# Mix pass of a chained attention kernel: probabilities divided before their transposes, lengths by column groups, work moved between engines

## What was changed

In the mix pass the row sums are taken on VectorE after the exponential, inverted, and multiplied into the probabilities on GpSimd before they are transposed. The values are then used as the projection gives them, each head writes its output transposed into a 32-row group of one bank, and a single copy gives the input of the output projection. The bias of the values is folded into the output bias in the prologue. The first-row energies are computed with the queries as 32-wide weights and the keys as 128 moving columns, four column groups in one bank, and counted along the row. The normalisations move from VectorE to ScalarE, with a negated mean and a small product on GpSimd; the residual additions and bias additions move to GpSimd. The operand `w_cross` is filled up from 5 to 128 rows with zeros. All four step lists and all bank assignments are new; of these only a few lines are shown.

```diff
-    "mix": ("mix_in", "mix_att", L3_HEADS, L3_HD, 64),
+    "mix": ("mix_in", "mix_att", L3_HEADS, L3_HD, 32),
...
     "pe": """
...
+        ctx_in.x1T@3 self_att.causal.01@2 ctx_att.back.0@4 self_att.scores.01@2 self_att.scores.02@2
+        self_att.scores.00@2 self_att.scores.03@2 ctx_att.values.11@4 ctx_att.values.13@4 mix_att.turn.03@6
+        mix_in.k@5 ctx_att.back.1@4 mix_att.turn.02@6 ctx_in.q@3 pair.ncT@5 self_att.causal.10@2 mix_att.values.02@6
...
     "dve": """
...
+        mix_att.centre.03@6 mix_att.centre.02@6 mix_att.max.01@6 mix_att.centre.00@6 mix_att.centre.01@6
+        mix_att.sum.03@6 self_in.spread@2 mix_att.recip.03@6 pair.lnNstats@5 pair.lnNaggr@5 ctx_in.amax@3
...
-        w_cross = sb("w_cross", [5, D])
+        w_cross = sb("w_cross", [128, D])
...
-        vp3 = sb("vp3", [128, G, L3_HEADS, 64])
-        q0 = {p: sb("q0_" + p, [128, DH * G, 8]) for p in ("self", "ctx")}
-        nz = {p: sb("nz_" + p, [128, G * L0_HEADS], BF16) for p in ("self", "ctx")}
+        vp3 = sb("vp3", [128, G, D])
+        fc2_bk = sb("fc2_bk", [128, G, D])
+        q0 = {p: sb("q0_" + p, [128, DH * G, 32]) for p in ("self", "ctx")}
+        nz = {p: sb("nz_" + p, [128, S]) for p in ("self", "ctx")}
+        counts = {p: sb("counts_" + p, [128, 1]) for p in ("self", "ctx")}
+        counts_b = {p: sb("counts_b_" + p, [128, G * L0_HEADS], BF16) for p in ("self", "ctx")}
+        head_at = sb("head_at", [128, G * L0_HEADS])
+        den = [sb(f"den{r}", [128, 4]) for r in range(4)]
+        inv = [sb(f"inv{r}", [128, 4]) for r in range(4)]
...
+                for a in range(DH):
+                    for b in range(G):
+                        at = 32 * (G * a + b)
+                        nc.vector.tensor_copy(head_at[at:at + 32, b * 16:(b + 1) * 16].rearrange("p (r m c) -> p m r c", m=DH, c=2)[:, a],
+                                              ident[at:at + 32, at:at + 8].rearrange("p (r c) -> p r c", c=2))
...
+                dve.wait_ge(turned_b, 1)
+                nc.vector.tensor_copy(v3_turned[:, 0, :], pbank[6][:, 0:D]).then_inc(turned_b, 1)
+                dve.wait_ge(turned_b, 3)
+                nc.vector.tensor_tensor(rows["o_b"][:], rows["o_b"][:], pbank[7][:, 0:D], ALU.add)
...
-                        for w in latest(free, u_att["act"].done(f"exp.{b}{r}", g)):
+                        for w in latest(free, u_att["pool"].done(f"part.{b}{r}", g) if p == "mix" else u_att["act"].done(f"exp.{b}{r}", g)):
...
                         if p == "mix":
+
+                            t = banks.of("mix_att.out.0")
                             for c in range(G):
-                                t = banks.of(f"{att}.out.{c}")
                                 for a in range(DH):
-                                    last = nc.tensor.matmul(t[a * 64:(a + 1) * 64, r * 128:(r + 1) * 128], VP[p][:, c, DH * r + a, :],
+                                    at, n = (DH * r + a) % 4 * 32, r // 2 * W + c * S
+                                    last = nc.tensor.matmul(t[at:at + 32, n:n + S], vp3[:, c, (DH * r + a) * 32:(DH * r + a + 1) * 32],
                                                             src[:, c * DH + a, :], start=True, stop=True)
...
-                        for b in range(G):
-                            for a in range(DH):
-                                out = t[:, b * 16:(b + 1) * 16].rearrange("p (r m c) -> p m r c", m=DH, c=2)[:, a]
-                                last = nc.tensor.matmul(out, KT[p][:, a, b * S:(b + 1) * S],
-                                                        q0[p][:, a * G + b, :].rearrange("p (r c) -> p r c", c=2), start=True, stop=True)
+                        for a in range(DH):
+                            for b in range(G):
+                                at = 32 * (G * a + b)
+                                last = nc.tensor.matmul(t[at:at + 32, 0:S], q0[p][:, a * G + b, :], KT[p][:, a, b * S:(b + 1) * S], start=True, stop=True)
...
-                        nc.tensor.matmul(t[:, 0:G * L0_HEADS], ones_b[:], nz[p][:], start=True, stop=True)\
+                        nc.tensor.matmul(t[:, 0:G * L0_HEADS], ones_b[:], counts_b[p][:], start=True, stop=True)\
...
-                    mix_out={**{f"back.{b}": back("mix", "mix_out", b) for b in range(G)},
-                             "attT": turned("mix_out", "attT", nat["ATT"], lambda g: mix_out["dve"].done("norm.", g)),
-                             "o": project("mix_out", "o", proj_natural, "o3", trn["ATTT"], mix_out["dve"], "obias", lambda g: mix_out["act"].done("attT", g)),
-                             "h6T": turned("mix_out", "h6T", nat["H6"], lambda g: mix_out["dve"].done("ln6", g)), "u": u}), "pe")
+                    mix_out={"o": project("mix_out", "o", proj_natural, "o3", trn["ATTT"], mix_out["dve"], "res", lambda g: mix_out["act"].done("attT", g)),
+                             "h6T": turned("mix_out", "h6T", nat["H6"], lambda g: mix_out["act"].done("ln6", g)), "u": u}), "pe")
...
+                def attT(g):
+                    for w in latest(mix_out["pe"].before("o", g), mix_att["pe"].done("values.", g)):
+                        act.wait_ge(*w)
+                    nc.scalar.activation(flat(trn["ATTT"]), banks.of("mix_att.out.0")[:, :], ACT.Copy).then_inc(*mix_out["act"].mark("attT"))
...
+                def norm(key, unit, src, dst, frees):
+
+                    st = steps[unit]
+
+                    def go(g):
+                        for w in latest(*(who.before(what, g) for who, what in frees), st["pool"].done(key + "nmr", g)):
+                            act.wait_ge(*w)
+                        for b in range(G):
+                            last = nc.scalar.activation(dst[:, b, :], src[:, b, :], ACT.Identity, bias=nmr[key][:, b:b + 1],
+                                                        scale=rs[key][:, b:b + 1])
+                        last.then_inc(*st["act"].mark(key))
+                    return {key: go}
...
+                def v3(g):
+
+                    for w in latest(mix_att["pe"].before("values.", g), mix_in["pe"].done("v", g)):
+                        act.wait_ge(*w)
+                    nc.scalar.activation(flat(vp3), banks.of("mix_in.v")[:, :], ACT.Copy).then_inc(*mix_in["act"].mark("v"))
...
+                        nc.vector.tensor_scalar(nmean[key][:], mv[key][:, :, 0], -1.0, None, ALU.mult)
                         nc.vector.tensor_scalar(ve[key][:], mv[key][:, :, 1], EPS, None, ALU.add)\
                             .then_inc(*st["dve"].mark(key + "ve"))
-
-                    def apply(g):
-                        for w in latest(*(who.before(what, g) for who, what in frees)):
-                            dve.wait_ge(*w)
-                        for w in latest(st["pool"].done(key + "pow", g)):
-                            dve.wait_ge(*w)
-                        for b in range(G):
-                            last = nc.vector.tensor_scalar(dst[:, b, :], src[:, b, :], mv[key][:, b, 0:1], rs[key][:, b:b + 1],
-                                                           ALU.subtract, ALU.mult)
-                        last.then_inc(*st["dve"].mark(key))
...
+                def sums(r):
+
+
+                    def total(g):
+                        for w in latest(mix_att["pool"].before(f"part.0{r}", g), mix_att["act"].done(f"exp.0{r}", g)):
+                            dve.wait_ge(*w)
+                        nc.vector.tensor_reduce(den[r][:], probs.of(f"mix_att.centre.0{r}")[:], AX, ALU.add).then_inc(*mix_att["dve"].mark(f"sum.0{r}"))
+
+                    def recip_(g):
+                        for w in latest(mix_att["dve"].done(f"sum.0{r}", g), mix_att["pool"].before(f"part.0{r}", g)):
+                            dve.wait_ge(*w)
+                        nc.vector.reciprocal(inv[r][:], den[r][:]).then_inc(*mix_att["dve"].mark(f"recip.0{r}"))
+                    return {f"sum.0{r}": total, f"recip.0{r}": recip_}
...
+                    def count(g):
+                        for w in latest(st["dve"].before("spread", g), st["dve"].done("nz", g)):
+                            dve.wait_ge(*w)
+                        nc.vector.tensor_reduce(counts[p][:], nz[p][:], AX, ALU.add).then_inc(*st["dve"].mark("count"))
+
+                    def spread(g):
+                        for w in latest(st["pe"].before("len", g), st["dve"].done("count", g)):
+                            dve.wait_ge(*w)
+                        nc.vector.tensor_scalar(counts_b[p][:], head_at[:], counts[p][:], None, ALU.mult).then_inc(*st["dve"].mark("spread"))
...
-                def bias(g):
-                    for w in latest(pair["dve"].before("lnF", g), ffn["pe"].done("fc2", g)):
-                        dve.wait_ge(*w)
-                    nc.vector.tensor_tensor(nat["X3"][:], banks.of("ffn.fc2")[:, :].rearrange("p (b d) -> p b d", b=G),
-                                            rows["fc2_b"][:].unsqueeze(1).to_broadcast([128, G, D]), ALU.add)\
```

(107 more changed lines are left out.)

252 lines of the change are left out of this document (124 added, 128 removed).

## The computation

```python
# L0: causal self-attention (16 heads of 16), cross-attention to ctx, feed-forward
lengths = jnp.sum(energy[:, :, 0, :] != 0, axis=-1)           # counts the first query row of each head
energy = jnp.where(cols >= lengths[:, :, None, None], -jnp.inf, energy)
score = softmax(energy / sqrt(dk)); out = einsum('bhst,bhtk->bhsk', score, V) * m
x1 = layernorm(x + z, ln1_g, ln1_b)                           # and ln2 and ln3 likewise
# L1: single-head attention of layernorm(x) on layernorm(ctx), an inner width of 4, self-attention
h = gelu(attended @ fc1_w.T + fc1_b); cross = h @ fc2_w.T + fc2_b
out = norm_F + gamma2 * (cross + gamma1 * self_attended)
# L2: x + softmax(x @ ctx.T) @ ctx
# L3 ("mix"): 8 heads of 32, then a recurrence over the 128 positions
x = residual + mha(layernorm(x), layernorm(ctx), W_qkv, b_qkv, W_o, b_o)
U = (layernorm(x) @ W_in.T + b_in) @ Bmat
s = silu(s @ A.T) + u_t                                       # for each position
out = x + s @ Cmat + program_probs.mean(1) @ W_prog.T + b_prog
```

## The kernel as it stood

| What | Value |
| --- | --- |
| time, median of 3 | 4470.65 us (4469.39 to 4470.91) |
| the profiled execution's own time | 4469.49 us |
| its span | 4467.7 us |
| TensorE busy | 4269.0 us, 96% |
| TensorE weight loads busy | 3576.6 us, 80% |
| VectorE busy | 3766.1 us, 84% |
| ScalarE busy | 2742.3 us, 61% |
| GpSimd busy | 2125.0 us, 48% |
| TensorE's share of the chain that ended last | 92% |
| a 128x512 row maximum on VectorE (L1083) | 679 ns |
| a 128x512 product on GpSimd (L1356) | 1281 ns |

### Its profile

How to read it: one execution, slowest core, us unless ns; L and a number is a source line. 1 busy time by engine, 2 the same in 40 slices (tenths; PEclk the granted TensorE clock), 3 DMA queues, 4 the chain that set the end, 5 groups by cost and what they waited for, 6 DMA issues and landing times.

```text
span 4467.7 us, 111509 instructions
## 1 busy us (share of the span) xinstructions
PE 4269.0 (96%) x38182; PEld 3576.6 (80%) x38309; DVE 3766.1 (84%) x10020; ACT 2742.3 (61%) x5761; POOL 2125.0 (48%) x2084
## 2 busy tenths in 40 slices
PE   1899999999999999999999999999999999999859
PEld 1678888888888888888888888888888888888745
DVE  2579988898999899889898989899889988998734
ACT  0466666666666666666666666666666666666522
POOL 0244454455445544554455445544554455445424
PEclk9899999999999999999999999999999999999979
DMA  4001010000101000101010101010101010000037
GB/s 99 18 20 31 19 31 29 22 27 29 31 19 30 29 31 19 31 29 31 19 31 28 31 19 31 29 31 19 31 29 31 19 31 29 29 21 26 19 92 264
DMA packets 127574, 159.95 MB, mean 36 GB/s; under 512 B 23925, under 2 KB 114362, under 8 KB 122618
## 3 DMA queue, kind: packets, MB, share of 16 engines
q1 hardware_dynamic: 127034, 152.93, 11.3%
HBM read 115.01 MB, written 37.88 MB: 34 GB/s over the span
## 4 chain that ended last, share of the span: by engine, by line
PE 92%; DVE 1%; issue 1%; POOL 1%; DMA 1%; ACT 1%; DVEq 0%; SPq 0%; ACTq 0%; POOLq 0%
PE bank L622 17%; PE bank L692 13%; PE bank L630 13%; PE bank L614 8%; PE bank L662 8%; PE bank L722 6%; PE bank L803 4%; PE bank L735 4%; PE bank L717 3%; PE bank L852 2%; PE bank L768 2%; PE bank L641 2%; PE bank L841 1%; PE bank L679 1%; PE bank L868 1%; PE bank L1470 1%
## 5 line engine op out<-in xcount | busy, mean ns | idle before, releaser
L939 ACT ACTIVATE prob<-prob 128x512 f32<-128x512 f32 x1280 | 781.9, 635 | 539.7 <-DVE prob L1094 538.8
L1083 DVE TENSOR_REDUCE mx<-bank 128x4 f32<-128x512 f32 x1280 | 841.1, 679 | 68.3 <-PE bank L662 53.6
L1347 POOL TENSOR_TENSOR rs_ln<-ve_ln,half 128x2 f32<-128x2 f32 x320 | 226.4, 707 | 1389.3 <-DVE ve_ln L1062 1389.2
L929 ACT ACTIVATE turned<-bank 128x512 f32<-128x512 f32 x960 | 547.7, 598 | 543.6 <-PE bank L614 407.0
L1094 DVE TENSOR_TENSOR prob<-bank,mx 128x512 f32<-128x512 f32 x1280 | 850.2, 682 | 36.5 <-PE bank L692 7.6
L949 ACT ACTIVATE probT<-bank 128x512 f32<-128x512 f32 x1280 | 724.0, 604 | 172.1 <-PE bank L692 161.8
L692 PE MATMUL bank<-ident,prob 128*128 128x128 f32 x5120 | 735.5, 279 | 13.2 <-ACT prob L939 9.0
L692 PEld LDWEIGHTS bank<-ident,prob 128*128 128x128 f32 x5120 | 582.2, 143 | 112.4 <-issue 55.9
L622 PE MATMUL bank<-turned,shared 128*128 128x256 f32 x2560 | 614.9, 383 | 2.0 <-ACT turned L929 1.9
L622 PEld LDWEIGHTS bank<-turned,shared 128*128 128x128 f32 x2560 | 468.0, 191 | 78.7 <-issue 23.1
L1394 POOL TENSOR_SCALAR shared<-turned,half_of 128x512 f32<-128x512 f32 x256 | 400.3, 1575 | 138.3 <-ACT turned L929 138.3
(11 more groups left out here) (215 smaller groups left out, 8265.8 us busy)
## 6 DMA issues: line engine op xcount, KB each, us to landing
shared<-in_x SPq DMA_DIRECT2D x128, 256.0 KB, 3.7
CB<-in_ctx SPq DMA_DIRECT2D x64, 256.0 KB, 3.7
CC<-in_ctx SPq DMA_DIRECT2D x64, 256.0 KB, 2.7
mod<-mod_rows SPq DMA_DIRECT2D x64, 256.0 KB, 3.4
residual<-X SPq DMA_DIRECT2D x64, 256.0 KB, 3.7
out<-turned SPq DMA_DIRECT2D x16, 1024.0 KB, 4.8
turned<-residual SPq DMA_DIRECT2D x14, 1024.0 KB, 6.8
shared<-in_ctxb SPq DMA_DIRECT2D x2, 2048.0 KB, 7.3
```

Of the source, the lines that this page charges most:

```text
L929: nc.scalar.activation(dst, banks.of(f"{unit}.{name}")[:, 0:n], ACT.Copy).then_inc(*st["act"].mark(name))
L939: nc.scalar.activation(flat(t), flat(t), ACT.Exp, scale=SCALE[p]).then_inc(*st["act"].mark(f"exp.{b}{r}"))
L1083: nc.vector.tensor_reduce(m[:], banks.of(f"{att}.tile.{b}{r}")[:, :].rearrange("p (h t) -> p h t", h=4), AX, ALU.max)\
```

## Timing with the edit

New time over old: 0.9782, so faster.

The changed kernel takes 4372.68 us, median of 4 runs (4371.57 to 4374.0), against 4470.23 us before: a ratio of 0.9782, with a 95% interval of 0.9765 to 0.9799, or 97.6 us less. That is faster, and less than half of the 206 us that the forecast of 4265 us came to.

What follows compares the result with a forecast made beforehand. TensorE was taken to bound the kernel in the steady loop. 4471 us less 215 of removed TensorE work, plus 25 given back, is about 4280, lowered to 4265 for better grouped scores; range 4190 to 4350 us.

Steps and rivals of the forecast that it cites:

- The direction and the bound: Steady loop: TensorE busy 66.80 of 67 us, so work taken from it comes off the time; chance of faster 0.93.
- a saving of 215 us: TensorE, all 64 groups: mix transposes 74, ATT transposes 38, first-row energies 88, wider w_cross and narrower mix values 15.
- 25 given back: Longer mix chain, with four shared probability buffers kept longer: a loss of 0.4 us a step, 25 us.
- 15 more by feel: Lowering of the forecast from about 4280 to 4265 us, because better grouped scores may overlap more.
- the prices of the removed work: TensorE: 74 us for mix-pass transposes, 38.4 for those of ATT, 88 for reshaped first-row energies.
- 112 us for the twelve: Transposes removed from a step: 8 of 24 in the mix pass, 74 us, and those of ATT, 38.4 us.
- a saving of 88 us: First-row energies: 1024 matmuls with 32-wide weights at 34 ns, 35 us, instead of 61.6 + 61.2 us.
- The 10 to 20 us for narrower mix values and the wider w_cross: TensorE matmuls of mix values and w_cross: may bring another 10 to 20 us, entered in the sum as 15.
- the lean for better grouped scores: Score matmuls on TensorE: better grouped they may overlap more, so the forecast went from about 4280 to 4265 us.
- The shares forecast for VectorE, ScalarE and GpSimd: Busy shares of the new span: VectorE 80%, ScalarE 75%, GpSimd 70%, each still below TensorE.
- The rival: Added GpSimd work and longer mix chain stop TensorE 4 us a step, 256 us: about 4510 us; chance of slower 0.05.

## Afterwards

### Why the prediction was wrong

**The direction and the bound were right.** The forecast was that TensorE fills every loop step and that work taken from it comes off the time. In the changed kernel it waits 1.6 us in 1280 of the steady loop, with its granted clock at 1.00, and the loop step fell from 64.09 to 62.31 us. The forecast was 4265 us: a saving of 215 us, 25 given back, and 15 more by feel, 206 in all. It missed by 108 us: 97.6 were saved.

**Main cause of the measured outcome.** The gain comes from TensorE's removed work, above all twelve 128x128 transposes a step and the reshaped first-row energies. Put to the test on the changed kernel, adding twelve transposes a step cost 69.5 us, and putting the old energies back cost 36.7 us: together 106 us, about the whole gain of 97.6. By difference, everything else that the change does, the narrower mix values, the filled-up `w_cross`, the new orders, the moved work, sums to about nothing; none of these was tried alone, and the sum takes it that the parts add up.

**The step that failed: the prices of the removed work, busy time divided by count.** The forecast took 145 and 150 ns for a transpose, 112 us for the twelve. From start to start one takes 109 ns among its kind; the transposes of the two groups that lost the twelve take 1.36 us a step less by the starts, 87 us, and twelve more of them in the changed kernel added 69.5 us, as 0.23 us a step of waiting went away with them. The forecast also took 34 ns for each record of the energies' new form, as in the long runs of the value products, and a saving of 88 us. Alone in its place, a call of 8 such records takes 0.36 us and another 0.15 at its edges, against 0.81 for the old form, and the measured worth is 36.7 us. By these two tests the terms were 94 us too large, of the 108 missed; by the starts of the removed transposes it is 76. A group's busy time holds what happens to stand at its edges, and the price of a long run is not that of a short one. What is written ahead of the prediction, that a matmul adds its group's busy time divided by the count, does not hold.

**The 10 to 20 us for narrower mix values and the wider w_cross, and the lean for better grouped scores.** The mix values stood in one run of 32 records before and stand in three now: 127.3 us of busy time became 123.8. `w_cross` went from 72.9 to 66.0 us. By busy time that is 10 us, the low end of the forecast, but another term was left out. The self and cross values, not changed at all, rose from 280.5 to 316.6 us of busy time (by the starts 0.41 us a step, 26 us): the new list cuts their runs, and a step has 29 changes between work on the full array, on some columns and on some rows instead of 22. The scores, 379.4 us before and 373.8 after, gained next to nothing: a run of two, three or four calls takes about 1.1 us alike (one of four 1.23), but they stood in five such runs already before. Now they stand in four, one of them of five calls that takes 2.03 us. That the order alone makes such a difference is shown on the kernel before: cutting one run of four value calls into three, with the same instructions, cost 0.52 us a step at that place, and 87 us in all with the waits that it set off.

The Trainium skill, in "TensorEngine Tiling (Array Packing)", section "Key Properties", states that changing the tiling mode, and not just the tile, drains TensorE. The trace agrees in that time is lost at each change: four transposes take 0.44 us among their kind and 0.53 before 32-column work, and the last call of a run of 32-column calls 0.36 us instead of 0.22. What the engine does in that time it does not show.

**The other engines.** The shares forecast for VectorE, ScalarE and GpSimd (80, 75 and 70%) came out at 80, 73 and 66%. The rival, that GpSimd's added work and the longer mix chain stop TensorE, is refuted for the loop as far as GpSimd goes: with its new operations cut to two columns, 542 us less of its busy time, the step stayed at 62.31 us and the time fell by 6.7 us only. That the 25 us allowed for this are near in size to a real loss is luck: 0.4 us a step was not lost in the loop, but some 16 us of the 113.5 that the steps saved were given back outside it, mainly where the pipeline empties. Single operations of VectorE do run slow beside GpSimd's, 1720 ns instead of 682, but no wait of TensorE in the loop came of it.

**What stayed open.** Fewer lone runs should have brought 65 to 75 us more. With four calls moved in the changed kernel, and 23 changes of mode a step instead of 29, the time fell by only 13 us: the calls at these places took about 1.0 us a step less, and 0.7 came back, the largest parts as waits for copies by ScalarE that were not yet done. So the order is held by two things at once, the changes of mode and the time that results take to arrive. How much of the 29 changes a better order could save was not settled. The place in the order also decides whether the energies' longer chain pays: with that part alone put into the old order, TensorE waited 0.47 us a step for VectorE before the product for the lengths, and the kernel took 4482.94 us, 13 more than before. In the changed kernel, where that product comes 36 calls behind the energies, there is no such wait.

### What to carry to other kernels

Where TensorE runs back to back, price a call by the distance of the starts in the timeline, of the call and of its two neighbours, not by busy time over count; a small matmul form that looks four times as cheap in a long run may be worth less than half of that in short runs. Keep calls that use only a part of the array together, and count the changes of mode a step before and after a reordering. A new form that lengthens a chain through another engine can lose what it gains unless its consumer is moved back in the same change.

### What the runs showed of the hardware

A 32-column call of 8 records costs 0.218 us inside a run and 0.36 alone, with 0.09 us ahead and 0.06 behind. Its matmuls start in fours, one for each 32-column group, 7 ns apart, and the next four 0.11 us later, so that one comes to 27 ns in a long run from start to start. Two mix value calls that write different pairs of column groups take 0.59 us together when adjacent, and 0.56 each when apart. A run of two to four score calls on different 32-row groups takes 1.07 to 1.10 us (1.23 at one place).

The same VectorE product of values and validity takes 1720 ns in one place and 682 in the other, as a 128x512 addition did in the kernel before (1576 and 685 ns). VectorE rows of the changed kernel, then single operations:

```profile
L1253 DVE TENSOR_TENSOR shared<-shared,valid_self 128x512 f32<-128x512 f32 x64 | 110.1, 1720 | 0.0
...
L1253 DVE TENSOR_TENSOR shared<-shared,valid_ctx 128x512 f32<-128x512 f32 x64 | 43.6, 682 | 0.0
```

```profile
127.15 0.69 DVE L1253 TENSOR_TENSOR shared<-shared,valid_self 128x512 f32<-128x512 f32 x1
...
2078.13 1.27 POOL L1493 TENSOR_TENSOR X<-X,row_gam 128x512 f32<-128x512 f32 x1
2078.18 1.77 DVE L1253 TENSOR_TENSOR shared<-shared,valid_self 128x512 f32<-128x512 f32 x1
```

The slow one runs beside a 128x512 operation of GpSimd in each of 40 successive steps, and the first three times, where GpSimd runs nothing beside it, it takes 682 to 685 ns. The addition in the kernel before likewise: beside GpSimd's addition of `row_n_b` mostly 1.6 us, without one 683 ns three times; only once did it take 693 ns beside one. No run moved the one away from the other. ScalarE needs 593 to 616 ns for a normalisation of 128x256 where VectorE needed 401 to 410 ns.
